# Normalising the last batch in three parts, and moving the gate columns behind the first scores

### What does this kernel compute?

```python
h = _layernorm(x, axis=-1) * (1 + ca) + sa
x = x + ga * _L1_attn_ref(h, ...)
h = _layernorm(x, axis=-1) * (1 + cb) + sb
x = x + gb * _L1_ffn_ref(h, ...)

def _L1_ffn_ref(x, w_q, bn_gamma, bn_beta, keys, down_embed, up_embed):
    q = jnp.einsum('bnd,de->bne', x, w_q)
    mean = jnp.mean(q, axis=(0, 1))
    var = jnp.var(q, axis=(0, 1))
    q = (q - mean) * jax.lax.rsqrt(var + BN_EPS) * bn_gamma + bn_beta
    q = q.reshape(b, n, 2, H, KD).transpose(2, 0, 1, 3, 4)
    sim = jnp.einsum('pbnhd,hkpd->pbnhk', q, keys)
...
    scores, pk = jax.lax.top_k(all_scores, TOPK)
...
    h = gelu_new(jnp.einsum('bnd,bnhkd->bnhk', x, down_embed[indices]))
    h = jax.nn.softmax(scores, axis=-1) * h
    return jnp.einsum('bnhk,bnhkd->bnd', h, up_embed[indices])
```

### What was edited?

For the last batch alone the sum's normalisation is split into three parts: chunks 0 and 1, chunk 2, chunk 3. VectorE takes the first part's statistics within the last attention step, ahead of the last mixed output, and its last step is replaced by a written-out order in which the third chunk's statistics stand ahead of the last chunk's result. GpSimd, ScalarE and TensorE go part by part, each part with its own count of the semaphores. In the experts phase TensorE issues the gate columns behind the first chunk's scores, and ScalarE copies them behind the first exponentials.

```diff
+        LAST_PARTS = (slice(0, 2), slice(2, 3), slice(3, 4))
+
+        def parts(b):
+            return LAST_PARTS if b == B - 1 else (slice(0, TPB),)
...
                 def power_sum(b):
-                    pool.wait_ge(S["var1_ready"], b + 1)
                     since(pool, S["raw1_ready"], b)
-                    nc.gpsimd.tensor_tensor(rstd[1][:, :], var[1][:, :], m["mhalf"][:, 0:TPB], ALU.pow).then_inc(S["rstd1_ready"], 1)
+                    for n, chunks in enumerate(parts(b)):
+                        pool.wait_ge(S["var1_ready"], b + n + 1)
+                        nc.gpsimd.tensor_tensor(rstd[1][:, chunks], var[1][:, chunks], m["mhalf"][:, chunks], ALU.pow).then_inc(S["rstd1_ready"], 1)
...
                 def normalise_sum(b):
-                    act.wait_ge(S["shift1_ready"], b + 1)
                     since(act, S["h4_kept"], b)
                     since(act, S["cov_ps"], b)
-                    for c in range(TPB):
-                        ins = nc.scalar.activation(h4[:, c, 0:D], X[:, b * TPB + c, :], ACT.Identity, scale=rstd[1][:, c:c + 1], bias=shift[1][:, c:c + 1])
-                    ins.then_inc(S["raw1_ready"], 1)
+                    for n, chunks in enumerate(parts(b)):
+                        act.wait_ge(S["shift1_ready"], b + n + 1)
+                        for c in range(chunks.start, chunks.stop):
+                            ins = nc.scalar.activation(h4[:, c, 0:D], X[:, b * TPB + c, :], ACT.Identity, scale=rstd[1][:, c:c + 1], bias=shift[1][:, c:c + 1])
+                        ins.then_inc(S["raw1_ready"], 1)
 
                 def keep(b):
-                    act.wait_ge(S["h4_ready"], b + 1)
-                    nc.scalar.copy(H[:, b * TPB:(b + 1) * TPB, :], h4[:, :, 0:D]).then_inc(S["h4_kept"], 1)
+                    for n, chunks in enumerate(parts(b)):
+                        act.wait_ge(S["h4_ready"], b + n + 1)
+                        nc.scalar.copy(H[:, b * TPB + chunks.start:b * TPB + chunks.stop, :], h4[:, chunks, 0:D]).then_inc(S["h4_kept"], 1)
...
                 def moments(b):
 
-                    pe.wait_ge(S["h4_ready"], b + 1)
                     since(pe, S["cov_ready"], b)
                     since(pe, S["state_ready"], min(B * NSTATE, b * NSTATE + 6))
-                    for c in range(TPB):
-                        ins = nc.tensor.matmul(cov_ps, h4[:, c, 0:D], h4[:, c, 0:D + 1], start=(c == 0), stop=(c == TPB - 1), skip_group_check=True)
+                    for n, chunks in enumerate(parts(b)):
+                        pe.wait_ge(S["h4_ready"], b + n + 1)
+                        for c in range(chunks.start, chunks.stop):
+                            ins = nc.tensor.matmul(cov_ps, h4[:, c, 0:D], h4[:, c, 0:D + 1], start=(c == 0), stop=(c == TPB - 1), skip_group_check=True)
                     ins.then_inc(S["cov_ps"], 1)
...
-                def measure_sum(b):
-                    link = Chain(dve, S["tail_step"], b * MEASURES)
-                    dve.wait_ge(S["x_step"], (b + 1) * TPB)
+                def measure_sum(b, n=0):
+                    link, chunks = Chain(dve, S["tail_step"], (b + n) * MEASURES), parts(b)[n]
+                    dve.wait_ge(S["x_step"], b * TPB + chunks.stop)
                     since(dve, S["rstd1_ready"], b)
-                    layer_norm_stats(dve, link, lambda c: X[:, b * TPB + c, :], stats[1], mv[1], var[1][:, :], S["var1_ready"], met[:, :])
+                    dve.memset(met[:, :], 0.0)
+                    for c in range(chunks.start, chunks.stop):
+                        ins = dve.bn_stats(stats[1][:, c, :], X[:, b * TPB + c, :])
+                    link(ins)
+                    dve.memset(met[:, :], 0.0)
+                    for c in range(chunks.start, chunks.stop):
+                        ins = dve.bn_aggr(mv[1][:, c, :], stats[1][:, c, :])
+                    link(ins)
+                    dve.tensor_scalar(var[1][:, chunks], mv[1][:, chunks, 1], LN_EPS, None, ALU.add).then_inc(S["var1_ready"], 1)
                     link.ends_at(MEASURES)
...
-                def shift_sum(b):
-                    dve.wait_ge(S["rstd1_ready"], b + 1)
-                    dve.scalar_tensor_tensor(out=shift[1][:, :], in0=mv[1][:, :, 0], scalar=-1.0, in1=rstd[1][:, :], op0=ALU.mult, op1=ALU.mult).then_inc(S["shift1_ready"], 1)
+                def shift_sum(b, n=0):
+                    chunks = parts(b)[n]
+                    dve.wait_ge(S["rstd1_ready"], b + n + 1)
+                    dve.scalar_tensor_tensor(out=shift[1][:, chunks], in0=mv[1][:, chunks, 0], scalar=-1.0, in1=rstd[1][:, chunks], op0=ALU.mult, op1=ALU.mult).then_inc(S["shift1_ready"], 1)
...
-                def modulate_sum(b):
-                    hv = h4[:, :, 0:D]
-                    dve.wait_ge(S["raw1_ready"], b + 1)
-                    dve.tensor_tensor(hv, hv, rows(bc(b, CB)), ALU.mult).then_inc(S["sum_step"], 1)
-                    dve.wait_ge(S["sum_step"], b + 1)
-                    dve.tensor_tensor(hv, hv, rows(bc(b, SB)), ALU.add).then_inc(S["h4_ready"], 1)
+                def modulate_sum(b, n=0):
+                    chunks = parts(b)[n]
+                    hv, shape = h4[:, chunks, 0:D], [P, chunks.stop - chunks.start, D]
+                    dve.wait_ge(S["raw1_ready"], b + n + 1)
+                    dve.tensor_tensor(hv, hv, bc(b, CB).unsqueeze(1).to_broadcast(shape), ALU.mult).then_inc(S["sum_step"], 1)
+                    dve.wait_ge(S["sum_step"], b + n + 1)
+                    dve.tensor_tensor(hv, hv, bc(b, SB).unsqueeze(1).to_broadcast(shape), ALU.add).then_inc(S["h4_ready"], 1)
...
                     done(b, scores, 7)
+                    if b == B - 1:
+                        measure_sum(b)
                     done(b + 1, scores, 0)
                     done(b, mixed_outputs, 3)
                     done(b, result, 2)
...
-                for b in range(-2, B + 1):
+                for b in range(-2, B):
                     step(b)
 
+                shift_sum(B - 1)
+                measure_sum(B - 1, 1)
+                result(B - 1, TPB - 1)
+                measure_sum(B - 1, 2)
+                shift_sum(B - 1, 1)
+                modulate_sum(B - 1)
+                modulate_sum(B - 1, 1)
+                shift_sum(B - 1, 2)
+                modulate_sum(B - 1, 2)
+                add_moments(B - 1)
                 dve.wait_ge(S["cov_ready"], B)
...
-                act.wait_ge(S["gate_ps"], 1)
-                nc.scalar.copy(gateT[:, :], gate_ps).then_inc(S["gate_ready"], 1)
-                act.wait_ge(S["gate_ready"], 1)
+                def gate_columns():
+                    act.wait_ge(S["gate_ps"], 1)
+                    nc.scalar.copy(gateT[:, :], gate_ps).then_inc(S["gate_ready"], 1)
+                    act.wait_ge(S["gate_ready"], 1)
...
                     if exists(t + 1):
                         exps(t + 1, c + 1)
+                    if isinstance(t, int) and t == -1:
+                        gate_columns()
...
+                def gate_columns():
+                    pe.wait_ge(m["gate1_in"], 16)
+                    for b in range(B):
+                        ins = nc.tensor.matmul(gate_ps[:, b:b + 1], BC1[0:1, b, GB * D:(GB + 1) * D], m["ones"][0:1, 0:1], start=True, stop=True, skip_group_check=True)
+                    ins.then_inc(S["gate_ps"], 1)
...
                     if exists(t + 3):
                         sims(t + 3, c + 3)
+                    if isinstance(t, int) and t == -3:
+                        gate_columns()
                     if exists(t):
                         combine(t)
 
-                pe.wait_ge(m["gate1_in"], 16)
-                for b in range(B):
-                    ins = nc.tensor.matmul(gate_ps[:, b:b + 1], BC1[0:1, b, GB * D:(GB + 1) * D], m["ones"][0:1, 0:1], start=True, stop=True, skip_group_check=True)
-                ins.then_inc(S["gate_ps"], 1)
                 batches(pe, step, 3, 1)
```

### What did one profiled run look like?

One profiled execution on the slowest core, in us unless ns is written; L12 is line 12 of the kernel. 1 busy time (PEld: TensorE's weight loads), 2 busy tenths in 40 slices (PEclk: granted clock), 3 DMA queues, 4 the chain that ended last, 5 costly groups with the idle time before them and its releaser, 6 DMA issues. The chain is left out here.

```text
span 1442.3 us, 30103 instructions
## 1 busy us (share of the span) xinstructions
PE 1255.5 (87%) x9769; PEld 918.6 (64%) x9769; DVE 1149.4 (80%) x3478; ACT 1083.4 (75%) x2412; POOL 883.3 (61%) x561
## 2 busy tenths in 40 slices
PE   4784899989999899987999999669989999898997
PEld 1551466656666677764455554548878778787787
DVE  5983677776768499943788787669999999999997
ACT  4783688877866577654787777259999999999996
POOL 2773244333333235452454454269999999999996
PEclk7996899999999999998999999769999999999999
DMA  9001000000010000005322432000000000000000
GB/s 286 2 2 50 25 2 2 2 2 2 1 31 2 31 31 30 2 1 169 89 75 75 118 104 74 1 1 5 5 7 4 5 4 4 5 4 5 4 6 7
DMA packets 32748, 45.88 MB, mean 32 GB/s; under 512 B 4916, under 2 KB 23988, under 8 KB 32248
## 3 DMA queue, kind: packets, MB, share of 16 engines
q1 hardware_dynamic: 31480, 43.98, 10.0%
q10 hardware_dynamic: 1152, 0.41, 0.1%
HBM read 42.04 MB, written 2.34 MB: 31 GB/s over the span
## 5 line engine op out<-in xcount | busy, mean ns | idle before, releaser
L2531 POOL TENSOR_TENSOR e_pair<-e_ex 128x1024 f32<-128x1024 f32 x256 | 479.1, 1909 | 13.1 <-ACT e_ex L2557 13.1
L2777 DVE SCALAR_TENSOR_TENSOR e_share<-e_pair,e_best,e_ps 128x1024 f32<-128x1024 f32 x256 | 321.9, 1269 | 4.1 <-ACT e_ps L2565 3.1
L2565 ACT ACTIVATE e_ps<-e_pair,e_norm 128x1024 f32<-128x1024 f32 x256 | 284.2, 1116 | 29.8 <-DVE e_share L2777 22.8
L842 POOL TENSOR_TENSOR b_prob<-b_prob,b_rec 128x1024 f32<-128x1024 f32 x64 | 121.1, 1893 | 205.5 <-DVE b_rec L1089 205.5
L2674 PE MATMUL e_ps<-ident,e_share 128*128 128x128 f32 x2048 | 244.7, 273 | 0.1
L2674 PEld LDWEIGHTS e_ps<-ident,e_share 128*128 128x128 f32 x2048 | 227.9, 141 | 1.4 <-issue 1.1
L1870 POOL TENSOR_TENSOR d_decay<-d_grow,d_hide 128x512 f32<-128x512 f32 x64 | 86.8, 1376 | 84.9 <-DMA d_grow<-router_scores 84.9
L860 ACT ACTIVATE b_prob<-b_ps,b_nmax 128x256 f32<-128x256 f32 x256 | 117.0, 466 | 7.4 <-DVE b_nmax L1078 7.3
L1078 DVE TENSOR_REDUCE b_nmax<-b_ps 128x4 f32<-128x1024 f32 x64 | 77.3, 1208 | 16.4 <-PE b_ps L1005 16.1
L1910 ACT ACTIVATE d_decay<-d_decay,d_nsum 128x128 f32<-128x128 f32 x256 | 80.2, 389 | 11.4 <-POOL d_decay L1870 10.8
L964 PE MATMUL b_ps<-b_xnT,w_qkv_l_rows 128*128 128x512 f32 x128 | 70.9, 646 | 10.4 <-DVE LT L1118 3.8
(11 more groups left out here) (386 smaller groups left out, 2996.0 us busy)
## 6 DMA issues: line engine op xcount, KB each, us to landing
d_grow<-router_scores SPq DMA_DIRECT2D x32, 512.0 KB, 4.0
r_score<-token_scores SPq DMA_DIRECT2D x8, 512.0 KB, 4.0
d_eT<-router_scores SPq DMA_DIRECT2D x64, 64.0 KB, 4.4
BC<-mod_rows SPq DMA_DIRECT2D x1, 2560.0 KB, 9.3
BC<-mod_rows SPq DMA_DIRECT2D x1, 2304.0 KB, 10.0
X<-in_x SPq DMA_DIRECT2D x8, 256.0 KB, 6.8
out<-e_y SPq DMA_DIRECT2D x32, 64.0 KB, 1.5
e_wq_rows<-in_e_wq SPq DMA_DIRECT2D x1, 1024.0 KB, 6.4
```

The source lines that it names most:

```text
L842: nc.gpsimd.tensor_tensor(prob[:, g % 2, :, :], prob[:, g % 2, :, :], rec[:, g % 2, :].unsqueeze(2).to_broadcast([P, HPG, KSPAN]), ALU.mul ...
L2531: nc.gpsimd.tensor_tensor(pair[:, h % PAIR_SLOTS, :].rearrange("p (i j) -> p i j", j=NKEYS), ex[:, c % 2, 0, h, :].unsqueeze(2).to_broadca ...
L2565: nc.scalar.activation(scaled_ps(h), pair[:, h % PAIR_SLOTS, :], ACT.Copy, scale=norm[:, c % 2, h:h + 1]).then_inc(S["share_ready"], 1)
L2777: dve.scalar_tensor_tensor(out=share[:, h % SHARE_SLOTS, :], in0=pair[:, h % PAIR_SLOTS, :], scalar=best[:, c % 2, h, TOPK - 1:TOPK], in1= ...
```

### How long did it take before?

| | before |
|---|---|
| median of 3 runs | 1440.58 us |
| the profiled execution, its time and its span | 1444.1 us, span 1442.3 us |
| TensorE busy | 1255.5 us (87%) |
| VectorE busy | 1149.4 us (80%) |
| ScalarE busy | 1083.4 us (75%) |
| GpSimd busy | 883.3 us (61%) |
| GpSimd's outer products of the experts, 256 of them | 479.1 us, 1909 ns each |
| VectorE's choices of the experts, 256 of them | 321.9 us, 1269 ns each |
| mean granted TensorE clock | 0.951 |

### What did the forecast say?

It took a serial chain into GpSimd's outer products, which wait only once, to set the end. 1440.6 - 3.4 (tail) - 3.5 (gate passes) = 1433.7 us; predicted 1433.8 us, range 1431.0 to 1437.3.

### Did it help?

The kernel now needs 0.50% less time.

The changed kernel takes 1434.38 us in the median of 14 runs, the kernel before, run beside it, 1441.37 us. The ratio is 0.9950 with a 95% interval from 0.9938 to 0.9962, which is 5.5 to 8.9 us less. The profiled execution took 1432.24 us, its span is 1430.4 us (before: 1442.3 us).

What follows compares the result with a forecast made beforehand.

Steps and rivals of the forecast that it cites:

- two gains: Handover from gated stage to experts: 3.4 us from the last batch's tail and 3.5 us from the start of the experts.
- The tail of the gated stage: Last batch's normalisation: three chunks run ahead, one follows the last result; 4.2 us off the path, 3.4 us after losses.
- statistics: Tail of the gated stage: running three chunks ahead takes about 0.66 us of statistics off the serial path.
- scaling: Tail of the gated stage: three quarters of ScalarE's 1.65 us scaling, 1.24 us, leaves the serial path.
- the two modulating passes: Tail of the gated stage: VectorE's two passes of 0.69 us give an estimated 0.75 us off the path.
- moments: Tail of the gated stage: three quarters of PE's 2.09 us at the lower clock level, 1.57 us, leaves the path.
- The 0.8 us taken off in the forecast: Tail of the gated stage: deduction for third chunk's statistics delaying the last result (perhaps 0.3) and VectorE's earlier passes going first.
- The gate columns: Start of the experts: sixteen gate passes, 3.54 us on TensorE, move behind the first scores; gain 3.5 us.
- whatever brings that first product forward: Start of the experts: bringing GpSimd's first outer product forward brings the end forward too, as its products wait only once.
- The loop at its old rate: Expert loop: unchanged, repeats at its old rate, a microsecond or so either way with the clock in its first tiles.
- The way to the other side: Expert loop: VectorE and GpSimd meet differently, 256 products take 2.5% longer, 12 us, ending about 1446 us; chance of slower 0.04.

### Why was the prediction right, and where a step was not?

The forecast was 1433.8 us, 6.8 us less than the 1440.6 us it started from; measured were 1434.38 us, 7.0 us less than the kernel before beside it. **The main cause is that the serial way from the end of the last mixed output of the gated stage (VectorE's last `d_oT`) to the experts' first product on GpSimd became 8.2 us shorter (36.22 to 28.05 us in the traces), by 3.9 us in the tail of the gated stage and 4.3 us at the start of the experts, while the experts' loop behind it kept its work and nearly its length (493.15 and 492.58 us).** With the split normalisation alone that way took 31.41 us, with the gate columns' move alone 32.22 us.

That the forecast comes so close is in part luck. Its two gains add up to 6.9 us where the traces show 8.2, the interval of the measured gain is 5.5 to 8.9 us, and the same work of the loop took between 491.51 and 493.15 us in the traces of four kernels: the kernel before, the changed one, and each part alone.

- **The tail of the gated stage, forecast 3.4 us.** From the last write of X to the end of the last addition to `cov` it fell from 8.43 to 4.57 us, 3.87. By terms, forecast and measured: statistics 0.66 and 0.79; scaling 1.24 and 1.16; the two modulating passes 0.75 and 0.79; moments 1.57 and 1.30. The forecast had left out that the power of one chunk takes 0.73 us instead of 1.02, another 0.29. Against these 4.3 us, 0.5 were lost where VectorE did the earlier chunks' passes first: the last power was ready at 913.27, the shift began at 913.77. The 0.8 us taken off in the forecast also covered a later last write of X. No such loss shows between these two traces (1.99 and 1.94 us from the last mixed output to it), but not for want of one: TensorE's last output product took 1.19 us before, at a granted clock of 0.50 between 913.0 and 914.3 us, the lower level, and 0.68 us after, at 1.00 between 909.9 and 910.7 us, the upper one. In the kernel with the old tail and the gate columns moved, where that product also took 0.68 us, the last X was written after 1.49 us, so the split does cost about 0.45 us there.
- **The gate columns, forecast 3.5 us.** With them alone moved, the way from the keys phase's first operation to the first product fell from 24.42 to 20.92 us, 3.50. Issued twice behind the scores, they left the first product where it was: 5.94 us behind the scores' start, 5.95 with one set.
- **What the forecast did not have.** The barrier in front of the experts, read from the table load with which ScalarE starts them, opened 0.49 us behind the last VectorE operation in all four kernels with the split tail and 1.19 to 1.20 us in the two without. That is 0.7 us more for the split. The profile names TensorE's sequencer as the releaser in all of them. The traces show one more difference there: in the two kernels that open late, the DMA queue that the profile lists for instructions (q14) moved two packets of 8192 bytes that began right behind the opening, at 939.62 and 940.18 us in the kernel before, whose barrier opened at 939.60; in the four others its last packet had landed 3.6 to 3.9 us ahead of the opening, by 927.96 us in the changed kernel, whose barrier opened at 931.83. Whether that is the cause stays open.
- **The step that failed** is the premise that GpSimd's products, which never wait after the first, carry the gain: "whatever brings that first product forward" brings the end forward. With half of each product left out, GpSimd was busy 229.5 instead of 410.0 us of the same stretch and the loop kept its length (492.42 us from the first product to the end, 492.58 in the changed kernel), VectorE being busy 407.7 of 410 us in both. In the changed kernel the last product was done 1.13 us before ScalarE scaled it, and ScalarE was waiting for VectorE. GpSimd does not set the loop, and VectorE's busy time leaves it as the one that does. An engine without a gap was taken for the limit, while a second one beside it had none either. The forecast sum survived because this change brings both engines' first work forward alike: the first choice came 9.45 us behind the first product before and 9.62 after.
- **The loop at its old rate.** A chunk took 14.92 us in both. The way to the other side, in which a shifted start makes GpSimd and VectorE meet differently and each product takes 2.5% longer, did not come about: all products together kept GpSimd busy for 479.1 us in both kernels. The Trainium skill, SBUF — State Buffer, section "Who interferes with whom", says that a VectorE instruction with at most one SBUF input, outside the two-port modes, does not contend with GpSimd. The trace agrees for the costliest one: the choice reads one tensor from SBUF and the other from PSUM, beside one value per partition from SBUF, and it took 1270 ns beside full products and 1269 ns beside halved ones.

### What carries over to other kernels?

At a barrier between stages, look at what is serial across the engines and follows the last result: do all but the last piece ahead, and put behind the first needed operation what is not needed for it. Such a gain passes to the end if the next stage's limit starts from that point; measure the stretch within one trace, since unchanged stages ahead of it shifted by up to 5 us from trace to trace here. Before naming a limit, look for a second engine without idle time, and halve the work of one: if the loop keeps its length, that engine was not the limit. It can still be close behind: the 256 products after the change ran from 937.82 to 1416.92 us, 14.97 us for a chunk's eight, and the last was scaled at 1418.05. So shortening VectorE's 14.92 us a chunk alone would win little more than 1 us; that is worked out, not tried.

### What did the runs show of the hardware that had not been expected?

- A GpSimd product of 512 elements took 1050 ns on average; one of 1024 elements took 1871 ns in a row without a gap (413.6 us for 221; their single spans of 1936 ns overlap). Half of the elements took 0.56 of the time.
- The chunks of the experts' loop lie at 14.92 us with single ones at about 15.5 us, at changing places and up to twice in the chunks behind the first: 11th and 16th interval before, 22nd after, 11th with halved products, none with either part of the change alone or with the gate passes twice. The intervals are those between VectorE's weights (`e_wT`) of neighbouring chunks, but for the last few, where the loop drains. The first interval is 15.43 to 15.47 us in four of six traces and 14.84 in two. What the 0.6 us are stays open.
